# A Mamba layer's decay in a ring of three single-state PSUM banks, with scans of one state each

### What does this kernel compute?

```python
delta = softplus(xc @ W_dt + b_dt)          # per sequence: 256 steps x 256 channels
A = -exp(A_log)                             # 256 channels x 16 states
deltaA = exp(delta[..., None] * A)          # the decay
dx = delta * xc
def step(s, t):
    dA_t, dx_t, B_t, x_t = t
    s = dA_t * s + dx_t[:, :, None] * B_t[:, None, :]
    y = einsum('bdn,bn->bd', s, B_t) + Dp * x_t
    return s, y
y = ys * silu(z)
out = y @ W_out
```

### What does the change do?

The decay becomes a ring of three banks with one state each. ScalarE signals after each state, and waits for the scan of three states earlier; VectorE scans each state by itself, 512 elements, and waits for each state's decay. The count of `scanned` doubles, so GpSimd waits for both scans of a step as before. The bank that is left makes `ps_dx` two banks, one for each half; the copy of dx for a half now waits for the last unit's drives from the same half's bank. The order of work in each engine's list is the same.

```diff
-    ND, NSC = 2, 8
+    ND, NSC = 3, 8
...
-        ps_dx = m.ps("ps_dx", [P, UC])
-        decay = m.ps("decay", [P, ND, GS, SU, SEQ])
+        ps_dx = m.ps("ps_dx", [P, DI, UC])
+        decay = m.ps("decay", [P, ND, SU, SEQ])
...
+        def slot(n):
+
+            return n % ND
...
-                pool.wait_ge(scanned, u * NI + k + 1)
+                pool.wait_ge(scanned, (u * NI + k + 1) * GS)
...
-                nc.vector.tensor_tensor(states[:, k % NSC], ps_dx[:].unsqueeze(1).broadcast_to([P, GS, UC]),
+                nc.vector.tensor_tensor(states[:, k % NSC], ps_dx[:, h, :].unsqueeze(1).broadcast_to([P, GS, UC]),
...
             def scan(u, k):
-                dve.wait_ge(decay_ready, u * NI + k + 1)
...
-                flat = states[:, k % NSC].rearrange("p n c -> p (n c)")
-                nc.vector.tensor_tensor_scan(flat, decay[:, k % ND].rearrange("p n s t -> p (n s t)"), flat,
-                                             0.0, ALU.mult, ALU.add).then_inc(scanned, 1)
+                for g in range(GS):
+                    n = GS * k + g
+                    dve.wait_ge(decay_ready, GS * NI * u + n + 1)
+                    nc.vector.tensor_tensor_scan(states[:, k % NSC, g, :],
+                                                 decay[:, slot(n)].rearrange("p s t -> p (s t)"),
+                                                 states[:, k % NSC, g, :], 0.0, ALU.mult, ALU.add).then_inc(scanned, 1)
...
             def copy_dx(u, ph, h):
                 act.wait_ge(dx_ready, u + 1)
-                after(act, dve_driven, u * NVD + h * FIRST_HALF)
-                nc.scalar.copy(ps_dx[:], dx[:, ph % 2, h, :]).then_inc(dx_copied, 1)
+                after(act, dve_driven, (u - 1) * NVD + (FIRST_HALF, NVD)[h])
+                nc.scalar.copy(ps_dx[:, h, :], dx[:, ph % 2, h, :]).then_inc(dx_copied, 1)
 
             def exps(u, ph, k):
                 h, j = divmod(k, NJ)
-                after(act, scanned, u * NI + k - ND + 1)
...
                 for g in range(GS):
                     n = j * GS + g
-                    op = nc.scalar.activation(decay[:, k % ND, g, :, 1:SEQ], seqs(delta[:, ph % 2, h, :])[:, :, 1:SEQ],
-                                              ACT.Exp, scale=a_neg[:, h, n:n + 1])
-                op.then_inc(decay_ready, 1)
+                    n_of = GS * k + g
+                    after(act, scanned, GS * NI * u + (-1, 0, -2)[n_of] if n_of < ND else GS * NI * u + n_of - ND + 1)
+                    nc.scalar.activation(decay[:, slot(GS * k + g), :, 1:SEQ],
+                                         seqs(delta[:, ph % 2, h, :])[:, :, 1:SEQ],
+                                         ACT.Exp, scale=a_neg[:, h, n:n + 1]).then_inc(decay_ready, 1)
```

More of the change, by code:

```diff
@@ L894, in _ @@
             weights.await_on(dve)
-            nc.vector.memset(decay[:, :, :, :, 0:1], 0.0).then_inc(decay_zeroed, 1)
+            nc.vector.memset(decay[:, :, :, 0:1], 0.0).then_inc(decay_zeroed, 1)
             for h in range(DI):
```

### What does the profiler show before the change?

One profiled execution on the slowest core, in us unless ns is written; L12 is line 12 of the kernel. 1 busy time (PEld: TensorE's weight loads), 2 busy tenths in 40 slices (PEclk: granted clock), 3 DMA queues, 4 the chain that ended last, 5 costly groups with the idle time before them and its releaser, 6 DMA issues. The chain is left out here.

```text
span 1309.9 us, 14848 instructions
## 1 busy us (share of the span) xinstructions
PE 1121.7 (86%) x3680; PEld 592.4 (45%) x3680; DVE 1178.5 (90%) x1467; ACT 772.7 (59%) x1365; POOL 1151.3 (88%) x819
## 2 busy tenths in 40 slices
PE   5899999779688898988889889888888988987688
PEld 3676666657233343343333334334333333432366
DVE  4999999879289999999999999999999999899788
ACT  3544444377575756757566575765756657554295
POOL 5888878688189999999999999999999999999796
PEclk9999999979889998989989999998998999989989
DMA  5000000000040303113031130311303113030002
GB/s 179 1 1 0 0 0 0 1 1 2 33 188 39 129 0 130 77 54 130 1 129 77 54 129 0 129 69 62 130 0 129 74 56 129 1 129 0 1 33 97
DMA packets 14816, 78.37 MB, mean 60 GB/s; under 512 B 2848, under 2 KB 3616, under 8 KB 6432
## 3 DMA queue, kind: packets, MB, share of 16 engines
q1 hardware_dynamic: 14752, 77.70, 14.9%
HBM read 72.98 MB, written 4.72 MB: 59 GB/s over the span
## 5 line engine op out<-in xcount | busy, mean ns | idle before, releaser
L870 POOL TENSOR_TENSOR mamba_states<-mamba_states,mamba_b_all 128x1024 f32<-128x1024 f32 x256 | 597.9, 2362 | 31.8 <-DVE mamba_states L923 31.8
L923 DVE TENSOR_TENSOR_SCAN mamba_states<-mamba_decay,mamba_states 128x1024 f32<-128x1024 f32 x256 | 577.2, 2275 | 17.9 <-ACT mamba_decay L1149 17.9
L970 PE MATMUL mamba_ps_y<-mamba_states,ident 128*128 128x512 f32 x1024 | 498.6, 617 | 40.4 <-POOL mamba_states L870 40.3
L1149 ACT ACTIVATE mamba_decay<-mamba_delta,mamba_a_neg 128x510 f32<-128x510 f32 x512 | 331.1, 680 | 201.8 <-DVE mamba_states L923 199.4
L970 PEld LDWEIGHTS mamba_ps_y<-mamba_states,ident 128*128 128x128 f32 x1024 | 193.4, 196 | 304.9 <-issue 213.5
L913 DVE TENSOR_TENSOR mamba_states<-mamba_ps_dx,mamba_b_all 128x1024 f32<-128x1024 f32 x176 | 211.8, 1204 | 11.3 <-ACT mamba_ps_dx L1140 10.9
L864 POOL TENSOR_TENSOR mamba_states<-mamba_dx,mamba_b_all 128x1024 f32<-128x1024 f32 x80 | 188.9, 2361 | 0.2
L625 PE MATMUL att_ps_sum<-att_kv,att_triangle 128*128 128x288 f32 x512 | 142.5, 411 | 18.1 <-POOL att_kv L495 17.3
L495 POOL TENSOR_TENSOR att_kv<-att_qk,att_v_one 128x1152 f32<-128x1152 f32 x64 | 137.8, 2174 | 8.9 <-DVE att_qk L538 7.6
L625 PEld LDWEIGHTS att_ps_sum<-att_kv,att_triangle 128*128 128x128 f32 x512 | 91.6, 191 | 49.7 <-POOL att_kv L495 21.7
L970 PE MATMUL mamba_ps_y<-mamba_xc,mamba_d_diag 128*128 128x512 f32 x64 | 45.4, 798 | 70.4 <-DVE mamba_y_gated L931 70.4
(11 more groups left out here) (125 smaller groups left out, 1536.3 us busy)
## 6 DMA issues: line engine op xcount, KB each, us to landing
mamba_b_all<-b_rows SPq DMA_DIRECT2D x64, 1024.0 KB, 7.6
out_x<-x_res SPq DMA_DIRECT2D x16, 256.0 KB, 2.0
x_res<-in_x SPq DMA_DIRECT2D x1, 3584.0 KB, 13.2
x_res<-in_x SPq DMA_DIRECT2D x1, 512.0 KB, 3.6
conv_w<-in_conv_w SPq DMA_DIRECT2D x1, 512.0 KB, 4.7
b_rows<-mamba_b_t SPq DMA_DIRECT2D x16, 32.0 KB, 1.6
w_in<-in_W_in SPq DMA_DIRECT2D x1, 256.0 KB, 10.3
w_dt<-in_W_dt SPq DMA_DIRECT2D x1, 256.0 KB, 10.1
```

The source lines that it names most:

```text
L870: nc.gpsimd.tensor_tensor(states[:, k % NSC], states[:, k % NSC], b_all[:, ph % 2, GS * j:GS * (j + 1), :], ALU.mult).then_inc(read_out, 1)
L923: nc.vector.tensor_tensor_scan(flat, decay[:, k % ND].rearrange("p n s t -> p (n s t)"), flat, 0.0, ALU.mult, ALU.add).then_inc(scanned, 1)
L970: return nc.tensor.matmul(out, lhsT, rhs, start=start, stop=stop)
L1149: op = nc.scalar.activation(decay[:, k % ND, g, :, 1:SEQ], seqs(delta[:, ph % 2, h, :])[:, :, 1:SEQ], ACT.Exp, scale=a_neg[:, h, n:n + 1])
```

### How fast was the old version?

| quantity | value |
|---|---|
| time, median of 3 | 1309.82 us |
| profiled execution: its time, its span | 1311.65 us, 1309.9 us |
| PE busy | 1121.7 us, 86% |
| DVE (VectorE) busy | 1178.5 us, 90% |
| POOL (GpSimd) busy | 1151.3 us, 88% |
| ACT (ScalarE) busy | 772.7 us, 59% |
| mean granted TensorE clock | 0.955 |

### Did it help?

Change in run time: +0.66%.

The kernel after takes 1318.95 us (median of 5 runs, 1316.36 to 1321.01) against 1310.59 us for the kernel before on the same chip: 8.4 us more, a ratio of 1.0066 with a 95% interval of 1.0056 to 1.0077. The profiled execution took 1318.95 us with a span of 1317.1 us, 7.2 us above the 1309.9 us of before.

What follows compares the result with a forecast made beforehand. GpSimd (287.8 of 300 us busy) and VectorE (283.1) were taken to bind Mamba together. 15 us of added scans, less 6 for decays and 1 for dx, left net 8; GpSimd hides 2, so 6 more: 1316 us, range 1302 to 1333.

Steps and rivals of the forecast that it cites:

- the direction: Whole kernel: slower by over 0.2% at chance 0.55, within 0.2% at 0.18, faster by over 0.2% at 0.27.
- The price of a split: VectorE's scans in Mamba: 256 extra scans at 0.06 us add 15 us, with bounds of 8 and 30 us.
- The wait for decays: VectorE waiting for ScalarE's exponentials: needing one instead of two gives back a third of 17.9 us, 6 us.
- The copy of dx: ScalarE's copy for the next unit: starts about a microsecond later, as the second exponential waits for the turn's first scan.
- the second bank of dx: ScalarE's copy of dx: the extra bank removes a wait already met at that place, so only 1 us is credited.
- What the neighbours hide: GpSimd, as full as VectorE in Mamba, hides perhaps 2 us of VectorE's net 8 us.
- The rival: VectorE's decay and dx waits (28.8 us) vanish, splits cost 0.03 to 0.06 us: about 1296 us; faster by over 0.2%: 0.27.

### Why the direction and the size came out, and where the steps missed

**The main cause.** The change made the kernel 8.4 us slower, 1318.95 against 1310.59 us, ratio 1.0066 (1.0056 to 1.0077). The larger part is a stall that comes with scanning each step's two states by two instructions instead of one: at the two places where Mamba's loop over four units jumps back, VectorE now stands idle for 2.33 and 2.08 us with nothing to wait for, and before it did not. With that loop written out in full the changed kernel took 1313.83 us, 5.1 us less and 1.0026 (1.0015 to 1.0037) of before, while the kernel before with its loop written out took 1311.06 us, ratio 1.0001 (0.9992 to 1.0010). With the scans split and nothing else changed the stalls are there too, 4.2 us in sum, and the kernel took 1316.84 us, ratio 1.0037 (1.0017 to 1.0057). The smaller part, some 3 us, stays without the jumps: with the scans split, nothing else changed and the loop written out, the kernel took the same 1313.83 us, ratio 1.0022 (1.0013 to 1.0032). Of this part the traces show only 1.1 us in Mamba (907.6 us for Mamba in the changed kernel, 906.4 in the kernel before, both written out).

**The price of a split.** The prediction took 0.06 us for each of the 256 extra scans, 15 us in all, from the costs of tensor operations of 512 and 1024 elements. Measured: two scans of 512 take 2.25 us to the next start where one of 1024 took 2.20, so 0.05 us, and VectorE's busy time rose by 11.9 us (1178.5 to 1190.4). The step held, a little high.

The Trainium skill, VectorE: DVE Perf Modes, section on the TRN2 errata, says that the latency of SBUF is exposed between instructions, so that one large tile pays it once and many small ones each time. This trace agrees in kind, with 0.05 us for a second scan; what that time is made of, no run here separates.

**The wait for decays.** The prediction gave back a third of the 17.9 us, 6 us, because VectorE needs one exponential instead of two before it can go on. Measured, twice that came back: the wait fell to 5.5 us. The mechanism was right and the term too small; with four single-state banks the wait was 0.5 us, and with the split alone and the signals of before it stayed at 15.4.

**The copy of dx.** The prediction said that ScalarE's second exponential would make that copy about a microsecond later, put no time on it in its sum, and credited 1 us for the second bank of dx. This step failed in both halves. The wait did grow, from 10.9 to 22.5 us, but not because the copy is later. It grew as well with a ring of four banks (23.2 us), in which ScalarE may run as far ahead as before the change, so the depth isn't the reason. ScalarE does that copy at nearly the same moment as ever. These are its last operations ahead of and at the copy for the unit behind the first jump, timeline of ScalarE, first before, then after; Mamba as a whole starts 0.2 us later after the change.

```profile
688.16 0.59 ACT L1102 COPY mamba_z_gate<-mamba_bank_b 128x512 f32<-128x512 f32 x1 [0.79 <-PE mamba_bank_b L970]
688.64 1.30 ACT L1149 ACTIVATE mamba_decay<-mamba_delta,mamba_a_neg 128x510 f32<-128x510 f32 x2
689.87 0.58 ACT L1140 COPY mamba_ps_dx<-mamba_dx 128x512 f32<-128x512 f32 x1
```

```profile
688.41 0.59 ACT L1108 COPY mamba_z_gate<-mamba_bank_b 128x512 f32<-128x512 f32 x1 [0.79 <-PE mamba_bank_b L976]
688.89 1.30 ACT L1156 ACTIVATE mamba_decay<-mamba_delta,mamba_a_neg 128x510 f32<-128x510 f32 x2
690.13 0.57 ACT L1146 COPY mamba_ps_dx<-mamba_dx 128x512 f32<-128x512 f32 x1
```

The copy is 0.26 us later. It is set by a chain: ScalarE waits 0.79 us for TensorE's product, copies z, and comes to the copy of dx without a further wait. Before, VectorE lost 1.38 and 0.34 us to decays ahead of it and then 0.89 us to dx; after, it lost nothing to decays and 1.54 us to dx. The wait moved from one door to the next: decay and dx together were 28.8 us before and 28.0 after. The second bank shows no worth where the copy stands: with one bank the changed kernel took 1320.58 us, ratio 1.0073 (1.0056 to 1.0090), and waited 21.1 us for dx. Done two turns earlier, with both banks kept, the copy cost no wait beyond the 3.1 us of Mamba's start, and the kernel took 1315.48 us, ratio 1.0028 (1.0015 to 1.0040); but 17.2 of the 19.4 us came back as waits for decay and y.

**What the neighbours hide.** The prediction let GpSimd hide 2 us. VectorE's wait for the sum of y, which GpSimd's products feed, fell by 8.9 us (20.5 to 11.6). That the neighbours hide a part was right, and the term much too small: most units of Mamba without a jump take 54.6 us after the change, and before it units alternated between 54.2 and 55.0, which is 54.6 on average. So an undisturbed unit hides all of its 16 splits, 0.8 us, and not only a part. What holds the unit at 54.6 us was not tested.

**The term that was missing.** No step of the prediction looked at the jumps of the loop. They are worth 5.1 of the 8.4 us. Without them the forecast of 6 us more would have met about 3. The direction followed from the right cause in part, the extra scans, but that the size came out near is luck: the loss was forecast as work spread over all units, and most of it goes away with the two jumps. The predicted 1316 us and the range of 1302 to 1333 held since the terms that were too small (decay and y given back) and those left out (dx, jumps) nearly cancelled: +11.9 - 12.4 + 11.6 - 8.9 + 4.4 = +6.6 us in VectorE's account.

**The way to the other side.** The rival was that the waits for decay and dx vanish altogether, 28.8 us, for 1296 us. They did not, 28.0 us of them stayed. That the sum hardly moved is no rule: it was 23.7 us with a ring of four banks and one for dx (ratio 1.0048), 20.8 with the copy done earlier, and 40.2 in the kernel before with its loop written out, which took 1311.06 us all the same. A wait taken off VectorE came back here at another place, so its length said little about the time to be won.

**What stays open.** Why the jump now stalls VectorE is not settled. The stall comes with the split alone (4.2 us in all), so it is not the extra signals or the ring. The loop was written out for all engines at once, so that it is VectorE's own jump is read from its trace and not shown by a run. Two things change together: the loop's body has more of VectorE's instructions, and the last operations ahead of the jump are shorter and cover less of it. The last scan alone covers 1.1 us less, under half of the 2.33 us, so it isn't the length of that one operation alone. The Trainium skill, Runtime: NRT & Kernel Launch, section on instruction fetch mechanics, says that a taken branch whose target lies outside the two pages held forces a fetch before execution goes on. The trace agrees in so far as the stall has no releaser and goes away with the jump; that it is such a fetch, no run here shows. Nor is it settled whether the ring makes the jumps dearer: with the loop in place the split alone stood at 1.0037 (1.0017 to 1.0057) and the whole change at 1.0066 (1.0056 to 1.0077), while written out they stand at the same 1313.83 us. The profiled executions speak against it: there Mamba grew by 8.1 us with the split alone and by 7.0 with the whole change. Of the 3 us that stay without jumps, the traces of the written-out kernels put 1.1 us into Mamba and 1.4 ahead of it, where VectorE waits longer for TensorE in the first layer, which the change leaves alone. VectorE's first reduction of that layer starts between 24.4 and 26.3 us in the ten profiled executions, one for each kernel; whether that goes with the kernel or is chance, they can't tell.

### What carries over to other kernels?

Before a wait is bought off, look at what its engine's releaser is itself waiting for: here decay and dx both came from ScalarE's list, and 12.4 us saved at the first came back as 11.6 us at the second. Splitting an instruction on a nearly full engine in a loop can cost more than its 0.05 us: look at the jumps of the loop in the trace for idle time without a releaser, and write the loop out as a test. A second buffer showed no gain here as long as the copy that fills it stayed where it was.

### What was not expected of the hardware?

- Two jumps of a loop, free before, cost 5.1 us once each of VectorE's scans was two instructions, although the idle time at them is 2.33 and 2.08 us, 4.4 us in sum. The two units behind the first jump are longer as well, 55.5 and 55.1 us instead of 54.6; with the copy of dx two turns earlier, or with four single-state banks, they are not.
- In the changed kernel ScalarE shows the same kind of idle time (4.2 us in two stalls, the longest 2.2); with the split alone, and with a ring of four banks, it shows none, and VectorE's idle time at the jumps is nearly the same (4.2 and 4.4 us).
- Copying dx two turns earlier lowered the mean granted TensorE clock of the profiled execution from 0.954 to 0.944 (0.943 to 0.945 in all six runs), and the kernel got faster all the same, 1315.48 against 1318.95 us.
